# A graph layer whose edge rows come from three sources: five row tiles of each layer fetched by SyncE, one row at a time

## The chip, the cores and the metric

One core of one Trainium2 chip runs the whole program: four graph layers and a closing layer norm. The metric is the device time of one execution in microseconds (us), the median of three. Differences under about 0.3% can't be told from no change by it.

## The reference

There are 1250 nodes with 512 features and 40000 edges, sorted by destination. `x`, the layer's input, and the weights are float32.

```python
for l in range(4):
    e = edge_attr @ We + be                       # [E, 512], edge_attr is [E, 1]
    m = relu(x[src] + e)                          # one row of x for every edge
    agg = segment_sum(m, dst)                     # back to [N, 512]
    h = ((1.0 + eps) * x + agg) @ W1 + b1
    h = relu(batchnorm(h) * gamma + beta)         # statistics over the nodes
    x = relu(h @ W2 + b2)
out = layernorm(x_input + x)
```

## The kernel before, in words

A *tile* is 128 edges. The nodes make 10 blocks of 128 (`BLOCKS`), and each block is given 32 tiles (`STEP`; the last block has 25). The 32 tiles of a block are worked on as 8 *quads* of 4, numbered 0 to 7. `rows` is a ring of 32 slots, a slot for a tile of one block, so a slot is filled again for the next block once its quad has been summed.

For each tile the kernel needs the 128 rows of the node table that `src` names. They come from one of these sources:

- **GpSimd gathers.** One indirect DMA for a tile brings 128 rows of 2 KB from the table in HBM to a slot of `rows` (`gather_quad`, L543; `gather_early`, L570, for the first twelve tiles of a layer, which start while the table is still being written).
- **TensorE tiles.** For the quads that `pe_quads(l, i)` names, the last tile of the quad isn't gathered. VectorE makes one-hot matrices of its source numbers (`make_src_onehot`, L882), and TensorE multiplies them with the table that is kept in SBUF in two parts: 2 x 10 products, spread over the places between quads (`shares_of`, `gather_share`, L1395). The result stays in PSUM (`y_ps`).

VectorE then turns the rows of a tile into messages (`messages`, L1012: one instruction for a tile), in the order of the quads, and TensorE sums the messages of a quad (`sum_quad`, L1347). `v_ready[q]` and `quad_summed[q]` carry the two results. After the tenth block come the batch norm and the second product (`dense`, L1519), whose VectorE part adds `b2_bc` (L1216) and makes the next layer's table with `be_bc` (L1257). SyncE writes that table to HBM (L466).

SyncE's program is one list, done in its written order. Before the change, a layer of it is: wait for the end of the former layer (`params_free`), load W1 in layer 0, wait until block 1 is summed (L489), load `b2_bc` and `be_bc` (L490, L491), wait until quad 7 of block 8 is summed, load the four pieces of W2 into slots 28 to 31 of `rows` (L497) as these come free, wait for the batch norm, load the next layer's vectors and W1, write the table. The two bias buffers are read in `dense` alone.

How many tiles go where, before: TensorE computes 27 tiles in layer 0 and 36 in each later layer (135); the early gathers are 12 in each later layer; all others, 286 in layer 0 (19 of them from the input before the table stands) and 265 in each later one, are gathers of L543.

Of the kernel before, what the change touches and what calls it, by code (L numbers as in the profile page):

```python
# [27 lines left out]
def gnn_layers(nc, x_pad, src_t, src_late, dst_t, w_t, We, be, W1, W2, b2, vectors, eps, out):  # L28
    fp32 = mybir.dt.float32
    bf16 = mybir.dt.bfloat16  # L30
    fp32r = mybir.dt.float32r
    i32 = mybir.dt.int32
    ALU = mybir.AluOpType
    ACT = mybir.ActivationFunctionType

    P = 128
    L, D, _ = W1.shape
    C = D // P
    N = out.shape[0]
    BLOCKS = x_pad.shape[0] // P  # L40
# [5 lines left out]
    STEP = 2 * PAIR  # L46
# [12 lines left out]
    table = nc.dram_tensor("node_table", (N + 1, D), fp32, kind="Internal").ap()  # L59
# [26 lines left out]
    STEPS = [FULL] * (BLOCKS - 1) + [FINAL]  # L86


    def pe_quads(l, i):
        if i == BLOCKS - 1:  # L90
            return (1, 4)
        if l == 0 and i < 4:
            return (3, 7) if i else (4, 7)
        if i == 0:
            return (4, 7)
        if l == 0 and i % 2 == 0:
            return (1, 5, 7)
        return (1, 3, 5, 7)

    ON_PE = [[{STEPS[i][q][-1][1] for q in pe_quads(l, i)} for i in range(BLOCKS)] for l in range(L)]  # L100
    PE_TILES = [[(i, q) for i in range(BLOCKS) for q in pe_quads(l, i)] for l in range(L)]
# [48 lines left out]

    SHARES = [shares_of(l) for l in range(L)]
    FROM_X = (0, 1, 2, 3, QUADS - 1)
    ELSEWHERE = [[ON_PE[l][i] | (EARLY_TILES if l and i == 0 else set()) for i in range(BLOCKS)] for l in range(L)]
    LANDINGS = [[[16 * sum(tile not in ELSEWHERE[l][i] for _, tile, _ in quad) for quad in STEPS[i]]
                 for i in range(BLOCKS)] for l in range(L)]

# [6 lines left out]
    with ctx:  # L163
# [3 lines left out]
        def sem(name):  # L167
            return ctx.enter_context(nc.semaphore(name))
# [152 lines left out]
        staged = sem("staged")  # L321
        table_written = [sem(f"table_written{g}") for g in range(len(WRITTEN))]
        zero_written = sem("zero_written")
        early_chain = sem("early_chain")
        early_src_ready = sem("early_src_ready")
        early_landed = {slot: sem(f"early_landed{slot}") for slot in ADD_ORDER}
# [47 lines left out]
        slow_cleared = sem("slow_cleared")  # L374
        slow_u = sem("slow_u")


        def y_stage(b):
            return rows[:, b, :]
# [71 lines left out]
        @block.sync  # L451
        def _(sp):
            sp.dma_start(src_all[:, :], src_t).then_inc(src_loaded, 16)
            sp.dma_start(dst_all[:, :], dst_t).then_inc(dst_loaded, 16)
            sp.dma_start(w_all[:, :], w_t).then_inc(w_loaded, 16)
            sp.dma_start(be_bc[:, :], be[0:1, :].to_broadcast([P, D])).then_inc(be_loaded, 16)
            sp.dma_start(We_bc[:, :], We[0:1, :].to_broadcast([P, D])).then_inc(We_loaded, 16)
            x_blocks = x_pad.rearrange("(b p) d -> p b d", p=P)
            for k in x_order:
                sp.dma_start(x_now[:, 2 * k:2 * k + 2, :], x_blocks[:, 2 * k:2 * k + 2, :]).then_inc(x_loaded[k], 16)  # L460

            sp.dma_start(table[ZERO_ROW:ZERO_ROW + 1, :], x_pad[0:1, :]).then_inc(zero_written, 16)

            def write_block(k, part=slice(0, D)):
                for a, z, n in real_rows(ORDER[k]):
                    sp.dma_start(table[n:n + z - a, part],  # L466
                                 rows[a:z, STEP // 2 + ORDER[k], part]).then_inc(table_written[group_of(k)], 16)


            def load_vectors(l):  # L470
                sp.dma_start(eps_cur[:, :], eps[l:l + 1, :].to_broadcast([P, 1])).then_inc(vectors_loaded, 16)
                sp.dma_start(vec[:, :, :], vectors[l:l + 1, :, :, :].rearrange("o p v c -> p (o v) c")).then_inc(vectors_loaded, 16)

            def load_W1(l):
                sp.dma_start(W1_sb[:, :, :], W1[l:l + 1, :, :].rearrange("o (c p) d -> p (o c) d", p=P)).then_inc(W1_loaded, 16)

            load_vectors(0)
            for k in range(BLOCKS):
                sp.wait_ge(staged, k + 1)
                write_block(k)  # L480
            for l in range(L):

                sp.wait_ge(params_free, 3 * l + 3)
                if l == 0:

                    for g in range(len(WRITTEN)):
                        sp.wait_ge(table_written[g], written_count(g, 1))
                    load_W1(0)
                sp.wait_ge(quad_summed[7], BLOCKS * l + 3)  # L489
                sp.dma_start(b2_bc[:, :], b2[l:l + 1, :].to_broadcast([P, D])).then_inc(added_loaded, 16)  # L490
                sp.dma_start(be_bc[:, :], be[l + 1:l + 2, :].to_broadcast([P, D])).then_inc(added_loaded, 16)  # L491

                sp.wait_ge(quad_summed[7], BLOCKS * (l + 1))
                for c in range(C):
                    if c:
                        sp.wait_ge(quad_summed[c - 1], BLOCKS * (l + 1) + 1)
                    sp.dma_start(W2_sb[:, c, :], W2[l, c * P:(c + 1) * P, :]).then_inc(W2_loaded, 16)  # L497
                sp.wait_ge(bn_ready, len(GROUPS) * (l + 1))
                if l == L - 1:

                    for k in x_order:
                        sp.dma_start(x_now[:, 2 * k:2 * k + 2, :],
                                     x_blocks[:, 2 * k:2 * k + 2, :]).then_inc(x_reloaded[k], 16)
                    for k, b in enumerate(ORDER):

                        sp.wait_ge(ln_ready, k + 1)
                        for a, z, n in real_rows(b):
                            sp.dma_start(out[n:n + z - a, :], rows[a:z, b, :]).then_inc(out_written, 16)
                else:
                    sp.dma_start(We_bc[:, :], We[l + 1:l + 2, :].to_broadcast([P, D])).then_inc(We_loaded, 16)  # L510
                    load_vectors(l + 1)
                    load_W1(l + 1)
                    for k in range(BLOCKS - 1):
                        sp.wait_ge(staged, BLOCKS * (l + 1) + k + 1)
                        write_block(k)
                    sp.wait_ge(half_staged, l + 1)
                    write_block(BLOCKS - 1, HALVES[0])
                    sp.wait_ge(staged, BLOCKS * (l + 2))
                    write_block(BLOCKS - 1, HALVES[1])
            for g in range(len(WRITTEN)):  # L520
                sp.wait_ge(table_written[g], written_count(g, L))
            sp.wait_ge(zero_written, 16)
            sp.wait_ge(out_written, WRITES)
# [301 lines left out]
        def _(dve):  # L825
# [97 lines left out]
                nc.vector.tensor_scalar(place1(i, 0, PLACED), cols_ps[:, 0:PLACED], target[:, 2 * i + 1:2 * i + 2], None,  # L923
                                        ALU.is_equal).then_inc(place_ready, 1)

            for _, group in itertools.groupby(BY_TILE, key=lambda place: place[:2]):
                (tile, _, i, q), steps = (places := list(group))[0], len(places)
                k, t = COLUMNS[i, q], STEP * i + tile
                nc.vector.tensor_copy(src_cols[:, k:k + steps], src_all[:, t:t + 2 * STEP * (steps - 1) + 1:2 * STEP])
                assert [place[2] for place in places] == list(range(i, i + 2 * steps, 2))  # L930
            for slot, k in EARLY_COLUMNS.items():
                tile = SLOT_TILE[slot][0]
                nc.vector.tensor_copy(src_cols[:, k:k + 1], src_all[:, tile:tile + 1])
# [45 lines left out]
            for k in (BLOCKS - 2, BLOCKS - 1):  # L979
                lo_part(dve, nc.vector, k, 0, lo_ready)  # L980

            dve.wait_ge(staged, BLOCKS)
            dve.wait_ge(We_ready, 1)
            dve.sem_inc(params_free, 3)
# [10 lines left out]
            def messages(q, l, i):  # L995

                dve.wait_ge(landed[q], landed_count(q, l, i))
                if l == 0 and i == 0 and q in FROM_X:
                    for slot, tile, _ in STEPS[i][q]:
                        if tile not in ON_PE[l][i]:  # L1000
                            last = nc.vector.tensor_tensor(rows[:, slot, :], be_ps, rows[:, slot, :], ALU.add)
                    last.then_inc(be_added, 1)
                    dve.wait_ge(be_added, FROM_X.index(q) + 1)
                for slot, tile, _ in STEPS[i][q]:
                    t = STEP * i + tile
                    We_of, row = We_ps[:, :], rows[:, slot, :]
                    if tile in ON_PE[l][i]:

                        k = PE_TILES[l].index((i, q))
                        dve.wait_ge(tile_gathered, PE_DONE[l] + k + 1)  # L1010
                        We_of, row = We_bc[:, :], y_ps[k % 2][:, :]
                    last = nc.vector.scalar_tensor_tensor(rows[:, slot, :], We_of, negw_all[:, t:t + 1], row,  # L1012
                                                          ALU.mult, ALU.max)
                last.then_inc(v_ready[q], 1)
# [144 lines left out]
            def slow_edges(l):  # L1159
# [5 lines left out]
                dve.wait_ge(lo_ready, BLOCKS * (l + 1))  # L1165
                for q in FROM_X:
                    dve.wait_ge(landed[q], landed_count(q, 0, 0))
                for q in (0, 1, 2, 7):
                    dve.sem_inc(quad_summed[q], BLOCKS)
                for g in range(len(WRITTEN)):  # L1170
                    dve.wait_ge(table_written[g], written_count(g, l + 1))
                nc.vector.memset(sums, 0.0).then_inc(slow_cleared, 1)
# [417 lines left out]
```

## Time and profile before

| | |
|---|---|
| median of 3 runs | 1584.2 us (1580.6 to 1586.2) |
| the profiled execution | 1585.5 us, of which the span from first to last instruction is 1583.7 |
| TensorE matmul busy | 95% of the span |
| VectorE busy | 85% |
| GpSimd busy | 67%, 1062 table gathers of L543 |
| granted TensorE clock, mean | 0.99 |
| DMA engines busy, mean of the slices | about 0.75 in the edge part of a layer, 0.3 to 0.5 between layers |

An edge part of a layer takes some 335 us and `dense` some 50. A busy share alone doesn't say what is full: GpSimd's 67% counts the instruction, not what lies between two of them, and a matmul's end is modelled. The waits of each engine, by line, say more.

### The profile page before, as it was taken

What the parts mean: (1) busy time and instruction counts of PE and PEld (TensorE: products, weight loads), DVE (VectorE), ACT (ScalarE), POOL (GpSimd) and SP (SyncE); (2) the same over time, 40 slices, a digit from 0 to 9 for tenths busy, and PEclk for the clock granted to TensorE, in tenths of its full rate; (3) what the DMA queues carried; (4) which work ended last, traced back from release to release, by engine and by line L of the source; (5) the groups of instructions that cost most, each with busy time, mean ns of one, the idle gap of its engine ahead of it and who ended that gap; (6) DMA issues with size and microseconds to landing.
All of it is one profiled execution on the core that took longest, in us unless ns stands there. A gap on an engine that the chain in (4) does not pass through costs nothing.

```text
span 1583.7 us, 22055 instructions
## 1 busy us (share of the span) xinstructions
PE 1499.1 (95%) x8599; PEld 940.3 (59%) x8599; DVE 1347.2 (85%) x2239; ACT 283.7 (18%) x658; POOL 1065.7 (67%) x1126
## 2 busy tenths in 40 slices
PE   6699899999889999999989999999998999999998
PEld 5355555656456666666555666666654666666663
DVE  7999889896898788887788888888868888888877
ACT  3011111114401111111611111111170111111114
POOL 6777777772577777777077777777617777777740
PEclk9999999999999999999999999999999999999999
DMA  8777777774577777777377777777737777777753
GB/s 310 219 224 210 210 210 210 210 219 149 179 210 224 211 210 210 210 210 229 108 209 210 224 210 210 210 211 210 221 105 220 210 223 210 211 210 211 209 171 133
DMA packets 107585, 324.72 MB, mean 205 GB/s; under 512 B 20650, under 2 KB 21802, under 8 KB 107476
## 3 DMA queue, kind: packets, MB, share of 16 engines
q0 software_dynamic: 89360, 292.89, 63.8%
q1 hardware_dynamic: 18116, 30.37, 5.6%
q8 instruction: 70, 1.15, 0.3%
q14 instruction: 39, 0.32, 0.1%
HBM read 310.37 MB, written 12.80 MB: 204 GB/s over the span
## 4 chain that ended last, share of the span: by engine, by line
PE 71%; POOL 14%; DVE 8%; issue 5%; DMA 1%; ACT 0%; SPq 0%; DVEq 0%; POOLq 0%; ACTq 0%
PE y_ps L1395 31%; PE pair_ps L1347 14%; POOL rows L543 14%; PE y_ps L1519 8%; PE h_ps L1466 7%; DVE rows L1012 5%; PE uT_ps L1453 2%; PE uT_ps L1446 2%; PE uT_ps L1439 1%; PE uT_ps L1429 1%; DVE src_onehot L882 1%; PE y_ps L1418 1%; PE y_ps L1530 1%; DMA node_table<-rows 1%; PE y_ps L1477 1%
## 5 line engine op out<-in xcount | busy, mean ns | idle before, releaser
L543 POOL DMA_INDIRECT rows<-node_table,src_all x1062 | 1006.3, 948 | 329.8 <-issue 323.4
L1012 DVE SCALAR_TENSOR_TENSOR rows<-We_ps,negw_all,rows 128x512 f32<-128x512 f32 x1117 | 756.4, 742 | 41.7 <-DMA rows<-node_table,src_all 40.5
L1395 PE MATMUL y_ps<-table_parts,src_onehot 128*128 128x512 f32 x2700 | 708.1, 407 | 14.1 <-DVE src_onehot L882 14.1
L1395 PEld LDWEIGHTS y_ps<-table_parts,src_onehot 128*128 128x128 f32 x2700 | 490.3, 190 | 266.8 <-issue 157.6
L1347 PE MATMUL pair_ps<-rows,onehot 128*32 128x512 f32 x2504 | 339.9, 611 | 52.9 <-DVE rows L1012 52.7
L882 DVE TENSOR_TENSOR src_onehot<-y_ps,src_bc 128x1280 fp32r<-128x1280 f32 x135 | 199.9, 1483 | 0.0
L1012 DVE SCALAR_TENSOR_TENSOR rows<-We_bc,negw_all,y_ps 128x512 f32<-128x512 f32 x135 | 100.0, 741 | 111.0 <-PE y_ps L1395 110.6
L673 ACT COPY pair_sb<-pair_ps 128x512 f32<-128x512 f32 x80 | 47.0, 588 | 653.1 <-PE pair_ps L1347 653.1
L1466 PEld LDWEIGHTS h_ps<-uT,W_sb 128*128 128x128 f32 x1184 | 135.2, 192 | 31.7 <-issue 31.7
L1347 PEld LDWEIGHTS pair_ps<-rows,onehot 128*32 128x32 f32 x2504 | 51.1, 108 | 161.1 <-issue 121.1
L1466 PE MATMUL h_ps<-uT,W_sb 128*128 128x128 f32 x1184 | 142.7, 278 | 0.0
L1519 PE MATMUL y_ps<-rows,hT 128*128 128x512 f32 x288 | 124.2, 592 | 0.0
L570 POOL DMA_INDIRECT rows<-node_table,early_src x36 | 37.4, 1040 | 126.1 <-DMA node_table<-rows 116.5
L679 ACT COPY uT<-uT_ps 128x512 f32<-128x512 f32 x40 | 23.5, 587 | 455.2 <-PE uT_ps L1453 455.2
L1519 PEld LDWEIGHTS y_ps<-rows,hT 128*128 128x128 f32 x288 | 54.7, 190 | 67.3 <-issue 57.4
L753 ACT ACTIVATE hT<-hT,bn_bias,bn_scale 128x128 f32<-128x128 f32 x160 | 65.7, 481 | 6.9 <-DVE bn_bias L1053 6.9
L686 ACT ACTIVATE hT<-h_ps,vec 128x128 f32<-128x128 f32 x144 | 41.3, 372 | 99.1 <-PE h_ps L1466 99.1
L1453 PEld LDWEIGHTS uT_ps<-place,pair_sb 128*128 128x128 f32 x320 | 38.7, 191 | 31.7 <-issue 30.2
L876 DVE TENSOR_TENSOR onehot<-y_ps,local_all 128x512 f32<-128x512 f32 x80 | 53.6, 670 | 1.1 <-issue 0.8
L1216 DVE TENSOR_TENSOR rows<-y_ps,b_bc 128x512 f32<-128x512 f32 x36 | 24.8, 689 | 31.6 <-PE y_ps L1519 31.6
L1446 PE MATMUL uT_ps<-place,pair_sb 128*128 128x96 f32 x320 | 45.1, 285 | 0.0
L1453 PE MATMUL uT_ps<-place,pair_sb 128*128 128x64 f32 x320 | 44.2, 281 | 0.1
(132 smaller groups left out, 794.2 us busy)
## 6 DMA issues: line engine op xcount, KB each, us to landing
rows<-node_table,src_all POOLq DMA_INDIRECT x1062, 3.7
node_table<-rows SPq DMA_DIRECT2D x29, 256.0 KB, 3.7
x_now<-x_pad SPq DMA_DIRECT2D x10, 512.0 KB, 6.8
W_sb<-W SPq DMA_DIRECT2D x4, 1024.0 KB, 5.4
rows<-W SPq DMA_DIRECT2D x16, 256.0 KB
out<-rows SPq DMA_DIRECT2D x8, 256.0 KB
node_table<-rows SPq DMA_DIRECT2D x8, 224.0 KB
be_bc<-be SPq DMA_DIRECT2D x5, 256.0 KB, 5.5
```

The source lines that it names most:

```text
L543: nc.gpsimd.indirect_dma_start(rows[:, slot, :], None, source, bass.IndirectOffsetOnAxis(places[:, t:t + 1], 0)).then_inc(landed[q], 16)
L673: nc.scalar.copy(pair_sb[:, h, :], pair_ps[h][:, :]).then_inc(pair_copied[h], 1)
L753: nc.scalar.activation(hT[:, c, at:at + P], hT[:, c, at:at + P], ACT.Relu, bias=bn_bias[:, c:c + 1], scale=bn_scale[:, c:c + 1]).then_inc( ...
L876: return nc.vector.tensor_tensor(to, cols_ps[:, 0:WIN].unsqueeze(1).to_broadcast([P, tiles, WIN]), local_all[:, at:at + tiles].unsqueeze(2 ...
L882: nc.vector.tensor_tensor(src_onehot[:, k % 2, :, :], node_ps.unsqueeze(2).to_broadcast([P, BLOCKS, P]), src_column(at).to_broadcast([P, B ...
L1012: last = nc.vector.scalar_tensor_tensor(rows[:, slot, :], We_of, negw_all[:, t:t + 1], row, ALU.mult, ALU.max)
L1347: last = nc.tensor.matmul(pair_ps[h][WIN * win:WIN * (win + 1), :], onehot[:, h, tile - h * PAIR, :], rows[:, slot, :], start=t in firsts, ...
L1395: last = nc.tensor.matmul(y_ps[k % 2][:, :], src_onehot[:, k % 2, b, :], table_parts[:, part, b, :], start=(part, b) == PRODUCTS[0], stop= ...
L1446: nc.tensor.matmul(uT_ps[:, c, 0:PLACED], pair_sb[:, 0, f], place0(i), start=False, stop=False, skip_group_check=True)
L1453: last = nc.tensor.matmul(uT_ps[:, c, HALF:P], pair_sb[:, 1, c * P:(c + 1) * P], place1(i, 0, HALF), start=False, stop=True, skip_group_ch ...
L1466: last = nc.tensor.matmul(last_h(c) if apart else h_ps[:, c, :], W1_sb[:, k, c * P:(c + 1) * P], uT[:, k, :], start=(k == 0), stop=(k == C ...
L1519: last = nc.tensor.matmul(y_ps[m % 3][:, :], hT[:, c, at:at + P], W2_sb[:, c, :], start=(c == 0), stop=(c == C - 1))
```

## The change

Tile 31, the last tile of quad 7, of the blocks 1, 3, 5, 7 and 8 (`BY_ROW`) is now fetched by SyncE in every layer. For each of its 128 rows SyncE issues one DMA of 2 KB, whose place in the table is a register's value. The numbers are put in an unused corner of `hT` at the start (five small DMAs) and VectorE multiplies them once by the bytes of a row. SyncE loads them into registers sixteen at a time, 8 loads for a tile. The rows go to `be_bc` and `b2_bc` in turn, since these are free until `dense`. The third and later tiles wait until their buffer's tile before has landed and has been read (`v_ready[7]` of its block). VectorE waits for `rows_landed` ahead of that tile, and the loads of the two biases move from after block 1 to after quad 6 of the last block.

`pe_quads` changes with it. In a block of `BY_ROW` the TensorE tile of quad 7 goes to quad 6, and block 8 has one TensorE tile fewer. In each later layer TensorE has 35 tiles in place of 36 and GpSimd 261 gathers of L543 in place of 265; in layer 0 it is 25 in place of 27 and 283 in place of 286. In all that is 5 TensorE tiles and 15 gathers fewer, and 20 tiles or 2560 row DMAs on SyncE.

```diff
+    BY_ROW = [1, 3, 5, 7, 8]
+    ROW_TILE = STEP - 1
+    AT_ONCE = 16
+    ROW_BYTES = 4 * D
+    ROW_GUARD, ROW_PIECE = 192, 32
     def pe_quads(l, i):
         if l == 0 and i < 4:
-            return (3, 7) if i else (4, 7)
+            return (3, 6 if i in BY_ROW else 7) if i else (4, 7)
         if i == 0:
             return (4, 7)
-        if l == 0 and i % 2 == 0:
-            return (1, 5, 7)
-        return (1, 3, 5, 7)
+        if i == BLOCKS - 2:
+            return (1, 3, 5) if l else (1, 5)
+        if i in BY_ROW:
+            return (1, 3, 5, 6) if l or i > BLOCKS // 2 else (1, 3, 5)
+        return (1, 3, 5, 7) if l else (1, 5, 7)
...
+        row_buffers = [be_bc, b2_bc]
+        def row_numbers(m):
+            return hT[m:m + 1, :, ROW_GUARD:ROW_GUARD + ROW_PIECE].bitcast(i32)
+        def rows_count(l, m):
+            return 16 * P * (l * len(BY_ROW[m % 2::2]) + m // 2 + 1)
...
+            table_bytes = table[:, :].bitcast(u8).rearrange("(o n) d -> o (n d)", o=1)
+            def load_rows(m):
+                for c in range(C):
+                    for a in range(0, ROW_PIECE, AT_ONCE):
+                        _, places = nc.values_load_multi_w_load_instructions(
+                            row_numbers(m)[:, c, a:a + AT_ONCE], engines=[mybir.EngineType.SP],
+                            min_val=0, max_val=(N - 1) * ROW_BYTES,
+                            skip_runtime_bounds_check_because="src holds numbers of nodes")
+                        for k, place_of in enumerate(places):
+                            p = ROW_PIECE * c + a + k
+                            sp.dma_start(row_buffers[m % 2][p:p + 1, :].bitcast(u8),
+                                         table_bytes[:, bass.ds(place_of, ROW_BYTES)]).then_inc(rows_landed[m % 2], 16)
             load_vectors(0)
+            sp.wait_ge(cleared, 1)
+            for m, i in enumerate(BY_ROW):
+                sp.dma_start(row_numbers(m), src_late.bitcast(i32)[:, P * i:P * (i + 1)].rearrange(
+                    "o (c k) -> o c k", c=C)).then_inc(row_numbers_loaded, 16)
...
-                sp.wait_ge(quad_summed[7], BLOCKS * l + 3)
-                sp.dma_start(b2_bc[:, :], b2[l:l + 1, :].to_broadcast([P, D])).then_inc(added_loaded, 16)
-                sp.dma_start(be_bc[:, :], be[l + 1:l + 2, :].to_broadcast([P, D])).then_inc(added_loaded, 16)
+                if l:
+                    for g in range(len(WRITTEN)):
+                        sp.wait_ge(table_written[g], written_count(g, l + 1))
+                else:
+                    sp.wait_ge(row_places_ready, 1)
+                for m, i in enumerate(BY_ROW):
+                    if m > 1:
+                        sp.wait_ge(rows_landed[m % 2], rows_count(l, m - 2))
+                        sp.wait_ge(v_ready[7], BLOCKS * l + BY_ROW[m - 2] + 1)
+                    load_rows(m)
                 sp.wait_ge(quad_summed[7], BLOCKS * (l + 1))
                 for c in range(C):
                     ...   # W2, as before
+                sp.wait_ge(quad_summed[6], BLOCKS * (l + 1) + 1)
+                for m in range(len(BY_ROW) - 2, len(BY_ROW)):
+                    sp.wait_ge(rows_landed[m % 2], rows_count(l, m))
+                sp.dma_start(b2_bc[:, :], b2[l:l + 1, :].to_broadcast([P, D])).then_inc(added_loaded, 16)
+                sp.dma_start(be_bc[:, :], be[l + 1:l + 2, :].to_broadcast([P, D])).then_inc(added_loaded, 16)
...
+            dve.wait_ge(row_numbers_loaded, 16 * len(BY_ROW))
+            places = hT[0:len(BY_ROW), :, ROW_GUARD:ROW_GUARD + ROW_PIECE].bitcast(i32)
+            nc.vector.tensor_scalar(places, places, float(ROW_BYTES), None, ALU.mult).then_inc(row_places_ready, 1)
...
+                    if i in BY_ROW and tile == ROW_TILE:
+                        m = BY_ROW.index(i)
+                        dve.wait_ge(rows_landed[m % 2], rows_count(l, m))
+                        row = row_buffers[m % 2][:, :]
```

## Rows read from the trace of the kernel before

**Rows 1.** The costliest groups of the page: busy us, mean ns, idle before.
```profile
L543 POOL DMA_INDIRECT rows<-node_table,src_all x1062 | 1006.3, 948 | 329.8 <-issue 323.4
L1395 PE MATMUL y_ps<-table_parts,src_onehot 128*128 128x512 f32 x2700 | 708.1, 407 | 14.1 <-DVE src_onehot L882 14.1
```

**Rows 2.** All waits: engine, line, releaser: us, times, longest.
```profile
POOL rows L543 <- issue: 328.9, 1079, 0.3
```

**Rows 3.** Waits of PE, then of DVE, in layer 1's edge part, 423 to 756.
```profile
PE pair_ps L1347 <- DVE rows L1012: 5.2, 4, 2.1
DVE rows L1012 <- PE y_ps L1395: 34.9, 15, 4.1
DVE rows L1012 <- DMA rows<-node_table,src_all: 6.2, 7, 2.8
```

**Rows 4.** Timeline, end of layer 1's edge part: start us, us, what.
```profile
738.14 12.30 SPq L497 DMA_DIRECT2D rows<-W  x4
755.64 0.95 POOL L543 DMA_INDIRECT rows<-node_table,src_all  x1 [0.30 <-issue]
768.91 31.06 PE L1519 MATMUL y_ps<-rows,hT 128*128 128x512 f32 x72
```

**Rows 5.** Timeline, beginning of layer 1's edge part.
```profile
415.04 3.24 SPq L466 DMA_DIRECT2D node_table<-rows  x3
492.04 0.74 DVE L1012 SCALAR_TENSOR_TENSOR rows<-We_bc,negw_all,y_ps 128x512 f32<-128x512 f32 x1
```

**Rows 6.** SyncE's DMA issues, by line: duration ns min/median/max, first and last start.
```profile
L490 SPq DMA_DIRECT2D b_bc<-b x4: 332/333/333, 104.9 to 1269.1; - x4
L491 SPq DMA_DIRECT2D be_bc<-be x4: 428/438/443, 105.2 to 1269.5; - x4
L462 SPq DMA_DIRECT2D node_table<-x_pad x1: 952/952/952, 6.2 to 6.2; - x1
```

**Rows 7.** Timeline, SyncE: a bias load (495.79) and the next, then a two-row write.
```profile
495.79 0.33 SPq L490 DMA_DIRECT2D b_bc<-b  x1
496.17 0.44 SPq L491 DMA_DIRECT2D be_bc<-be  x1
...
1555.01 0.29 SPq L508 DMA_DIRECT2D out<-rows  x1
```

**Rows 8.** Timeline, each engine's first instruction after it loads one register.
```profile
29.56 0.69 DVE L876 TENSOR_TENSOR onehot<-y_ps,local_all 128x512 f32<-128x512 f32 x1 [0.78 <-issue]
31.94 0.20 ACT L704 ACTIVATE eps<-eps_cur 128x1 f32<-128x1 f32 x1 [0.57 <-issue]
```

**Rows 9.** The page's DMA packets by size, and GpSimd's queue: packets, MB, share.
```profile
DMA packets 107585, 324.72 MB, mean 205 GB/s; under 512 B 20650, under 2 KB 21802, under 8 KB 107476
...
q0 software_dynamic: 89360, 292.89, 63.8%
```

**Rows 10.** DMA, 772.1 to 777.4 (weight loads alone), then 1545 to 1554 (input reload).
```profile
DMA packets 809, 1.04 MB, mean 196 GB/s; under 512 B 304, under 2 KB 304, under 8 KB 809
q1 hardware_dynamic: 809, 1.04, 66.5%
...
q1 hardware_dynamic: 1359, 2.62, 80.2%
```

**Rows 11.** DMA queues, 14 to 24: gathers beside SyncE's loads and table writes.
```profile
DMA packets 1955, 3.95 MB, mean 395 GB/s; under 512 B 536, under 2 KB 536, under 8 KB 1955
q0 software_dynamic: 630, 2.07, 52.9%
q1 hardware_dynamic: 1325, 1.88, 51.8%
```

**Rows 12.** Gathers and median us to landing, 200 to 300, then 105 to 112.
```profile
rows<-node_table,src_all POOLq DMA_INDIRECT x80, 3.7
...
rows<-node_table,src_all POOLq DMA_INDIRECT x6, 4.5
```

**Rows 13.** `be_bc`: time to landing; then layer 1's last quads and first use of `b2_bc`.
```profile
DMA to landing us min/median/max: 4.2/5.5/5.7
...
759.82 1.91 PE L1347 MATMUL pair_ps<-rows,onehot 128*32 128x512 f32 x12
...
776.05 0.69 DVE L1216 TENSOR_TENSOR rows<-y_ps,b_bc 128x512 f32<-128x512 f32 x1 [3.90 <-PE y_ps L1519]
```

More of the change, by code:

```diff
@@ L32, in gnn_layers @@
     i32 = mybir.dt.int32
+    u8 = mybir.dt.uint8
     ALU = mybir.AluOpType
@@ L152, in gnn_layers @@
     FROM_X = (0, 1, 2, 3, QUADS - 1)
-    ELSEWHERE = [[ON_PE[l][i] | (EARLY_TILES if l and i == 0 else set()) for i in range(BLOCKS)] for l in range(L)]
+    ELSEWHERE = [[ON_PE[l][i] | (EARLY_TILES if l and i == 0 else set()) | ({ROW_TILE} if i in BY_ROW else set())
+                  for i in range(BLOCKS)] for l in range(L)]
     LANDINGS = [[[16 * sum(tile not in ELSEWHERE[l][i] for _, tile, _ in quad) for quad in STEPS[i]]
@@ L323, in gnn_layers @@
         zero_written = sem("zero_written")
+        row_numbers_loaded = sem("row_numbers_loaded")
+        row_places_ready = sem("row_places_ready")
+        rows_landed = [sem(f"rows_landed{k}") for k in range(2)]
         early_chain = sem("early_chain")
@@ L924, in make_place @@
                                         ALU.is_equal).then_inc(place_ready, 1)
-            for _, group in itertools.groupby(BY_TILE, key=lambda place: place[:2]):
-                (tile, _, i, q), steps = (places := list(group))[0], len(places)
+            first = 0
+            while first < len(BY_TILE):
+                tile, _, i, q = BY_TILE[first]
+                steps = 1
+                while BY_TILE[first + steps:first + steps + 1] and BY_TILE[first + steps][0::2] == (tile, i + 2 * steps):
+                    steps += 1
                 k, t = COLUMNS[i, q], STEP * i + tile
                 nc.vector.tensor_copy(src_cols[:, k:k + steps], src_all[:, t:t + 2 * STEP * (steps - 1) + 1:2 * STEP])
-                assert [place[2] for place in places] == list(range(i, i + 2 * steps, 2))
+                first += steps
             for slot, k in EARLY_COLUMNS.items():
@@ L1167, in slow_edges @@
                     dve.wait_ge(landed[q], landed_count(q, 0, 0))
-                for q in (0, 1, 2, 7):
+                for q in (0, 1, 2, 6, 7):
                     dve.sem_inc(quad_summed[q], BLOCKS)
+                dve.sem_inc(v_ready[7], BLOCKS)
                 for g in range(len(WRITTEN)):
```

## The prediction, made before the changed kernel ran

> **What bounds the kernel now.** I read the costliest groups first, then the waits, then the timeline at both ends of an edge part. GpSimd looks idle for a third of the span, but all of its idle time before a table gather is "issue" [rows 1, 2]: 0.30 us behind each of 1079 gathers, with no buffer or transfer behind it. A gather therefore costs 948 + 305 = 1.253 us, and the chain of 265 gathers of a later layer (332 us) never stands still. TensorE is as full: in layer 1 it waits 5.2 us for messages [rows 3], while VectorE waits 34.9 us for TensorE's tiles and only 6.2 us for gathers. So VectorE has slack, and GpSimd and TensorE end almost together. The last gather begins at 755.64, and the second product begins 13.3 us later [rows 4]. To shorten a layer, both engines must lose work.
>
> **What is removed.** GpSimd loses 4 gathers in each of three layers and 3 in layer 0: 4 x 1.253 = 5.0 us, 3 x 1.253 = 3.8 us, in all 18.8 us. TensorE loses 5 tiles of 20 products. 2700 products take 708.1 us [rows 1], so a tile takes 5.24 us: 5.2 us in a later layer, 10.5 in layer 0, in all 26.2 us. The smaller of the two counts in each layer, 18.8 us. VectorE loses five one-hot matrices, which its slack makes worthless.
>
> **What is added off the critical path.** The five loads of row numbers at the start and VectorE's one multiplication of 5 x 128 numbers are small: I take 0.25 us for the latter, on the path to layer 0's first message. VectorE's `rows_landed` wait costs nothing if the tile is there. Behind it on VectorE stand all later messages, and TensorE's sums wait for these.
>
> **What is moved.** The two bias loads leave the middle of the layer for its end, after quad 6 of the last block. In layer 1 the last sums begin at 759.82, and `b2_bc` is first used at 776.05 [rows 13]. Both issues take about 0.8 us [rows 7] and the slower load lands in at most 5.7 us, so it lands near 767.5 and leaves some 8 us. They are ahead of SyncE's wait for the batch norm and delay nothing. Were that cover gone, each us late would cost one us in a layer. TensorE's tile of quad 7 goes to quad 6, so its 20 products fall between two sums instead of in two halves: VectorE may wait up to 5.2 us there, four times a layer. I cost that at nothing, because TensorE itself doesn't stand still while VectorE waits, and VectorE already waits 34.9 us for it [rows 3].
>
> **The disputed cost: SyncE's time for a tile, T.** SyncE can begin a layer when the table is written. In layer 1 the last writes are issued by 418.3 [rows 5]; with about 3.7 us to land that is 422. Its fifth tile is read last in block 8. In the kernel before, that quad's sum releases the W2 loads at 738.14 [rows 4], 316 us after the start. Less 2 us for message and sums, 5 us for the shorter layer and 3 us for the last landing, five tiles must be issued within 306 us: T up to 61 us. At T = 62.2 us the gain is gone. (The first tile is needed at 492.04 [rows 5], 70 us after the start, and is less strict.)
>
> T is 128 issues and 8 loads of sixteen registers. An issue: SyncE's short ones take 0.29 us (a two-row write) and 0.33 us, and 0.44 us where one follows another of 128 rows; about 0.04 us lies between [rows 6, 7]. The only one-row issue took 0.95 us, but it stood behind 2.5 MB of input loads [rows 6]. The pitch is thus 0.33 to 0.48 us, and worse if 0.95 were its own cost. I take 0.37, near the short issues, since a row makes few packets: 47.4 us for a tile. A register load is not in the trace. One register, with a branch and several waits, fits in the 0.57 us ahead of ScalarE's and the 0.78 us ahead of VectorE's first instruction [rows 8]. Sixteen cost between almost nothing and 16 x 0.57 = 9.1 us; I take two of these gaps, 1.2 us, as one fetch with something for its length: 9.6 us for a tile. T = 57 us, five are 285 us, and 21 us are left. The ends are 42 us and 134 us, so this is a near thing.
>
> The profiled execution took 1585.5 us; less 18.8, plus 0.25, and 1 us for gathers that land later beside the rows, it would take 1568. The median lies 1.3 us below the profiled execution, so **1567 us**, 1.1% less.
>
> **The rivals.**
>
> *SyncE is late (slower).* If the issues follow each other at the bias pair's pitch of 0.48 us, T = 61.4 + 8 x 0.57 = 66 us. The fifth tile then comes 330 - 306 = 24 us late in each layer. TensorE's program has the tiles of block 9 behind that sum, so nothing of them is done meanwhile, and the delay counts in full: 1567 + 4 x 24 = 1663 us. It decides from T = 62.2 us. For it: each back-to-back pair of large issues shows that pitch. Against it: the two-row write was as close behind its neighbour and took 0.29 us [rows 7].
>
> *Each of the sixteen registers is fetched for itself (much slower).* If each costs half of the 0.57 us, a load is 4.6 us and T = 84 us: 1567 + 4 x 114 = 2023 us. Nothing in the trace excludes it. The Trainium skill, "Runtime: NRT & Kernel Launch", Instruction fetch mechanics, says about 200 ns for each register even in bulk. By its figure the load would be an estimated 3.2 us, T 73 us and the time 1803 us. No run here shows it yet.
>
> *The row DMAs fill the DMA engines (about no change).* GpSimd's 89360 packets are 80 for each of 1117 gathers, 16 of them small [rows 9]. Of the 2778 other packets under 512 bytes, SyncE's remaining DMAs explain 2746; the 32 left over fit the one-row DMA, in sixteen pieces of 128 bytes and sixteen completions. From two windows without gathers, 505 packets of 2 KB and 304 small ones took 56.4 us of engine time, 1280 and 79 took 115.5 us [rows 10]; that gives 88 ns and 40 ns. A row would take 32 x 40 ns = 1.3 us of engine time every 0.45 us, 18% of sixteen engines beside the gathers' 74%. Against harm: two queues together reach 104.7%, at 395 GB/s [rows 11]. For it: beside the bias loads a gather lands in 4.5 us, not 3.7 [rows 12]. If the gathers came to be paced by the engines, 1.3% more on each of 1064 at 1.253 us takes back 17 us: 1584 us. The Trainium skill, "DMA: Bandwidth & Descriptors", Specifications, warns that below 512 bytes a DMA reads, modifies and writes. If that doubled the sixteen data pieces, an estimate is 27% in place of 18%, still within the sum that rows 11 show.
>
> *TensorE's closer products hold it up (smaller gain).* A stall of 1 us in each of the four blocks of a layer takes back 4 us of 5 in three layers if GpSimd then waits too; about half of it is more likely, 1575 us.
>
> **How the numbers follow.** Differences under 0.3% (4.8 us) can't be told from none. The forecast (T under 61 us) has 0.59, SyncE late 0.19, registers one by one 0.06, full DMA engines 0.08, the smaller gain 0.06, and T between 61 and 62.2, about no change, 0.02. Faster: 0.59 + 0.06 = 0.65; same: 0.10; slower: 0.25. The forecast's own range is 1558 (TensorE's 26 us counts in full) to 1577. To leave out no more than 2 in 10, the range must reach into the late SyncE: at T = 65 us it is 1567 + 4 x 19 = 1643. I give 1558 to 1643.
>
> **What would show it.** In the profile of the changed kernel: SyncE's pitch of row issues and the gap at each sixteenth (right: under 0.40 us and about 1.2 us); the time from a layer's first row to its 640th (right: under 306 us); VectorE's wait for `rows_landed` (right: none; late: at block 8 only); the gathers still 1.253 us apart and landing within 4.5 us; the last gather of a layer 5.0 us earlier against its first; the biases landed before the first product's end. A wait of VectorE at row tiles, or a gather pitch above 1.27 us, would make the prediction wrong.

## The result: 0.4% slower, and the profile after

The changed kernel takes 1591.0 us (1589.5 to 1593.1, 13 runs) where the kernel before takes 1585.7 us (1580.6 to 1589.1, 13 runs): a ratio of 1.0037, with an interval of 1.0027 to 1.0047. The forecast was 1567 us and faster. The time lies within the range of 1558 to 1643 us, but by luck: the range reached that far for a late SyncE, and SyncE was not late.

In the lines below, PE is TensorE, DVE VectorE, POOL GpSimd and SPq SyncE; `b_bc` stands for `b2_bc`. First the disputed cost. This is SyncE's work of layer 1 in the timeline (start us, length us), and the two kinds of instruction by line (ns min/median/max):

```profile
419.27 51.28 SPq L511 DMA_DIRECT2D be_bc<-node_table  x128
471.91 51.37 SPq L511 DMA_DIRECT2D b_bc<-node_table  x128
524.64 51.14 SPq L511 DMA_DIRECT2D be_bc<-node_table  x128
577.14 51.09 SPq L511 DMA_DIRECT2D b_bc<-node_table  x128
634.39 50.99 SPq L511 DMA_DIRECT2D be_bc<-node_table  x128
...
L511 SPq DMA_DIRECT2D be_bc<-node_table x1536: 227/228/316, 36.8 to 1464.0; - x192
...
L505 SPq TENSOR_LOAD <-hT x160: 1134/1235/1403, 35.5 to 1457.8; - x160
```

A tile takes 52.6 us from its first row to the next tile's first (the fifth tile starts later, since it waits until its buffer is free). A row issue takes 0.228 us, a pitch of 0.322 us with the register move ahead of it, and a load of sixteen registers 1.24 us. The fifth tile is fetched by 685, some 50 us before it is read. No wait of VectorE for these rows is in the trace. GpSimd is relieved too, and this is the end of layer 1's edge part, to be held against [rows 4] (GpSimd's last gather, then the second product):

```profile
746.51 0.95 POOL L597 DMA_INDIRECT rows<-node_table,src_all  x1 [0.30 <-issue]
...
767.94 1.45 PE L1587 MATMUL y_ps<-rows,hT 128*128 128x512 f32 x3
```

The last gather begins 9.1 us earlier than in [rows 4], of which 4.2 come from layer 0, and the product only 1.0 us. Between them lie 21.4 us where it was 13.3. So the gathers gave what was forecast, and something else now ends the layer. The waits in the same stretch as [rows 3], 423 to 756, show what (us, times, longest):

```profile
PE pair_ps L1415 <- DVE rows L1079: 10.7, 14, 2.1
DVE rows L1079 <- PE y_ps L1463: 43.2, 20, 4.1
```

In this stretch VectorE no longer waits for a gather at all, but 8.3 us longer for TensorE's tiles, and TensorE waits for VectorE's messages 14 times and 10.7 us, where it was 4 times and 5.2 us. Where in a layer this happens is told by the start of each block, which is VectorE's first `onehot` instruction of the block (L876 before, L930 after). The differences of these starts are the times of the blocks. Here are the starts of blocks 1 and 2 of layer 2, before and then after:

```profile
847.33 0.68 DVE L876 TENSOR_TENSOR onehot<-y_ps,local_all 128x512 f32<-128x512 f32 x1
...
880.51 0.68 DVE L876 TENSOR_TENSOR onehot<-y_ps,local_all 128x512 f32<-128x512 f32 x1
```
```profile
846.35 0.68 DVE L930 TENSOR_TENSOR onehot<-y_ps,local_all 128x512 f32<-128x512 f32 x1
...
881.30 0.68 DVE L930 TENSOR_TENSOR onehot<-y_ps,local_all 128x512 f32<-128x512 f32 x1
```

Block 1 took 33.18 us and takes 34.95 us. Layer 2 stands for the layers 1 to 3, whose blocks 1 to 8 agree within 0.05 us; block 9 is reckoned to the second product's start:

| kernel, layer 2 | 1 | 2 | 3 | 4 | 5 | 6 | 7 | 8 | 9 |
|---|---|---|---|---|---|---|---|---|---|
| before | 33.18 | 34.62 | 34.64 | 34.62 | 34.63 | 34.64 | 34.62 | 34.63 | 32.41 |
| after | 34.95 | 34.07 | 36.40 | 34.07 | 36.38 | 34.08 | 36.38 | 32.67 | 31.83 |

Each of the blocks 1, 3, 5 and 7 is 1.76 us longer, and each of 2, 4 and 6 is 0.55 us shorter: together 5.4 us lost. Block 8, with a TensorE tile fewer, and block 9 are together 2.5 us shorter. Of this, 0.55 us is what the block behind a longer one gives back anyway (in e2_move_alone below, block 8 has all its TensorE tiles and takes 34.07 us). So the four pairs lose 1.2 us each, 4.8 us, and the missing tile gives 2.0 us. The layer is 2.8 us longer. Over the four layers, the second product begins 4.2 us earlier in layer 0, and then 3.2, 2.8 and 2.3 us are lost: the 4.2 us by which the span grew. The granted TensorE clock is not the cause: from 440 to 750 it is 0.99 before and 1.00 after, the upper level (2.4 GHz) in both.

The timeline of VectorE and TensorE in block 1 of layer 1 shows one of these blocks:

```profile
480.44 0.75 DVE L1079 SCALAR_TENSOR_TENSOR rows<-We_bc,negw_all,y_ps 128x512 f32<-128x512 f32 x1 [4.08 <-PE y_ps L1463]
481.11 1.48 DVE L936 TENSOR_TENSOR src_onehot<-y_ps,src_bc 128x1280 fp32r<-128x1280 f32 x1
481.33 4.86 PE L1463 MATMUL y_ps<-table_parts,src_onehot 128*128 128x512 f32 x20
482.51 2.06 DVE L1079 SCALAR_TENSOR_TENSOR rows<-We_ps,negw_all,rows 128x512 f32<-128x512 f32 x3
486.12 1.07 PE L1415 MATMUL pair_ps<-rows,onehot 128*32 128x512 f32 x8
486.23 0.75 DVE L1079 SCALAR_TENSOR_TENSOR rows<-We_bc,negw_all,y_ps 128x512 f32<-128x512 f32 x1 [1.66 <-PE y_ps L1463]
486.89 1.48 DVE L936 TENSOR_TENSOR src_onehot<-y_ps,src_bc 128x1280 fp32r<-128x1280 f32 x1
...
489.44 2.06 DVE L1079 SCALAR_TENSOR_TENSOR rows<-We_ps,negw_all,rows 128x512 f32<-128x512 f32 x3
...
491.41 0.74 DVE L1079 SCALAR_TENSOR_TENSOR rows<-We_ps,negw_all,be_bc 128x512 f32<-128x512 f32 x1
492.07 0.68 DVE L930 TENSOR_TENSOR onehot<-y_ps,local_all 128x512 f32<-128x512 f32 x1
...
492.21 1.06 PE L1415 MATMUL pair_ps<-rows,onehot 128*32 128x512 f32 x8 [0.62 <-DVE rows L1079]
...
495.53 1.07 PE L1415 MATMUL pair_ps<-rows,onehot 128*32 128x512 f32 x8 [0.43 <-DVE rows L1079]
```

The same place in the kernel before, from the wait at quad 5 to the sum of quad 7 (the message of quad 7's TensorE tile, at 492.04, is in [rows 5]):

```profile
484.23 0.75 DVE L1012 SCALAR_TENSOR_TENSOR rows<-We_bc,negw_all,y_ps 128x512 f32<-128x512 f32 x1 [4.11 <-PE y_ps L1395]
...
492.69 1.48 DVE L882 TENSOR_TENSOR src_onehot<-y_ps,src_bc 128x1280 fp32r<-128x1280 f32 x1
...
494.61 1.06 PE L1347 MATMUL pair_ps<-rows,onehot 128*32 128x512 f32 x8
```

In the changed kernel TensorE makes its 20 products in one go (481.33), and VectorE waits 1.66 us for them at quad 6. Behind that message comes a one-hot matrix of 1.48 us (486.89), which the old order had behind quad 7's messages (492.69), where TensorE's tile was. Only then, and behind three short instructions that the old order has there too, come quad 7's messages. TensorE gets there first and waits 0.62 us, and 0.43 us at the next quad. These 1.05 us make most of the 1.2 us that such a block and the next lose together.

### The profile page after: what moved, and what is told of

Read it like the earlier page. It is cut to its first block, busy times and chain, and to the rows that moved or that the text cites. A ratio compares the mean times of both kernels' runs of the same rounds, so it can differ in the third digit from the quotient of the medians.

```text
span 1587.9 us, 27141 instructions
## 1 busy us (share of the span) xinstructions
PE 1481.2 (93%) x8497; PEld 921.1 (58%) x8497; DVE 1340.0 (84%) x2235; ACT 283.4 (18%) x658; POOL 1051.8 (66%) x1111
## 2 busy tenths in 40 slices
DMA packets 111584, 326.35 MB, mean 206 GB/s; under 512 B 23010, under 2 KB 24162, under 8 KB 111436
## 3 DMA queue, kind: packets, MB, share of 16 engines
q1 hardware_dynamic: 23276, 35.62, 6.9%
## 4 chain that ended last, share of the span: by engine, by line
PE 61%; DVE 16%; POOL 15%; issue 6%; DMA 2%; SPq 0%; ACT 0%; DVEq 0%; POOLq 0%; ACTq 0%
PE y_ps L1463 25%; POOL rows L597 15%; PE pair_ps L1415 11%; DVE rows L1079 10%; PE y_ps L1587 8%; PE h_ps L1534 7%; DVE src_onehot L936 2%; PE uT_ps L1521 2%; PE uT_ps L1514 2%; PE uT_ps L1507 1%; PE uT_ps L1497 1%; DMA x_now<-x_pad 1%; PE y_ps L1486 1%; PE y_ps L1598 1%; DVE onehot L930 1%
## 5 line engine op out<-in xcount | busy, mean ns | idle before, releaser
L597 POOL DMA_INDIRECT rows<-node_table,src_all x1047 | 992.1, 948 | 325.3 <-issue 325.3
L1079 DVE SCALAR_TENSOR_TENSOR rows<-We_ps,negw_all,rows 128x512 f32<-128x512 f32 x1102 | 745.5, 741 | 24.8 <-DMA rows<-node_table,src_all 24.3
L1463 PE MATMUL y_ps<-table_parts,src_onehot 128*128 128x512 f32 x2600 | 687.2, 409 | 14.1 <-DVE src_onehot L936 14.1
L1463 PEld LDWEIGHTS y_ps<-table_parts,src_onehot 128*128 128x128 f32 x2600 | 472.1, 191 | 263.4 <-issue 158.0
L1079 DVE SCALAR_TENSOR_TENSOR rows<-We_bc,negw_all,y_ps 128x512 f32<-128x512 f32 x130 | 96.5, 742 | 133.8 <-PE y_ps L1463 133.7
L936 DVE TENSOR_TENSOR src_onehot<-y_ps,src_bc 128x1280 fp32r<-128x1280 f32 x130 | 192.5, 1483 | 0.0
L930 DVE TENSOR_TENSOR onehot<-y_ps,local_all 128x512 f32<-128x512 f32 x80 | 53.6, 670 | 1.1 <-issue 0.7
```

The source lines that it names most:

```text
L597: nc.gpsimd.indirect_dma_start(rows[:, slot, :], None, source, bass.IndirectOffsetOnAxis(places[:, t:t + 1], 0)).then_inc(landed[q], 16)
L930: return nc.vector.tensor_tensor(to, cols_ps[:, 0:WIN].unsqueeze(1).to_broadcast([P, tiles, WIN]), local_all[:, at:at + tiles].unsqueeze(2 ...
L936: nc.vector.tensor_tensor(src_onehot[:, k % 2, :, :], node_ps.unsqueeze(2).to_broadcast([P, BLOCKS, P]), src_column(at).to_broadcast([P, B ...
L1463: last = nc.tensor.matmul(y_ps[k % 2][:, :], src_onehot[:, k % 2, b, :], table_parts[:, part, b, :], start=(part, b) == PRODUCTS[0], stop= ...
```

## The experiments

Theory 1 says that the move of TensorE's tile from quad 7 to quad 6 costs the time. Its rivals are SyncE's row traffic (theory 2), and the message from the row buffer (theory 3). Each ratio is to runs of the kernel before that were made beside the experiment's. The blocks of layer 2 in each experiment (e4_four_a_load follows in the text):

| kernel, layer 2 | 1 | 2 | 3 | 4 | 5 | 6 | 7 | 8 | 9 |
|---|---|---|---|---|---|---|---|---|---|
| e1_quad7 | 33.19 | 34.62 | 34.64 | 34.62 | 34.63 | 34.64 | 34.62 | 33.23 | 31.83 |
| e2_move_alone | 34.94 | 34.06 | 36.40 | 34.08 | 36.37 | 34.08 | 36.40 | 34.07 | 32.42 |
| e3_rows_alone | 33.18 | 34.62 | 34.64 | 34.62 | 34.63 | 34.64 | 34.62 | 34.62 | 32.41 |
| e5_quad5_gone | 33.19 | 34.62 | 34.64 | 34.62 | 34.63 | 34.64 | 34.62 | 29.90 | 33.09 |
| e6_onehot_later | 33.54 | 34.26 | 35.00 | 34.26 | 34.99 | 34.29 | 34.98 | 32.87 | 31.86 |

**TensorE's tile back in quad 7 (e1_quad7).**

```diff
+    def pe_tile(i, q):
+        return STEPS[i][q][-2 if q == 7 and i in BY_ROW else -1][1]
...
-            return (3, 6 if i in BY_ROW else 7) if i else (4, 7)
+            return (3, 7) if i else (4, 7)
...
-            return (1, 3, 5, 6) if l or i > BLOCKS // 2 else (1, 3, 5)
+            return (1, 3, 5, 7) if l or i > BLOCKS // 2 else (1, 3, 5)
```

> The changed kernel with one thing put back: TensorE's tile of the blocks 1, 3, 5 and 7 is again in quad 7 (its third tile, the row tile stays its fourth), so its 20 products are again in two halves between sums. Counts of tiles, gathers and row DMAs are those of the changed kernel. Theory 1 (the move to quad 6 makes VectorE wait, and then TensorE): each pair of blocks loses its extra 1.19 us, four pairs in three layers, 14 us less than the changed kernel: about 1577 us, ratio to the kernel before 0.9945, blocks 1 to 7 at 34.63 us each. Theory 2 (SyncE's row traffic costs the time): as the changed kernel, 1591 us, ratio 1.0035. Theory 3 (VectorE's message from the row buffer is what is late): 1591 us too.

Measured: 1577.3 us, ratio 0.9947 (0.9934 to 0.9960). The blocks 1 to 7 are back at their old times, though the rows are fetched and used as in the changed kernel, so theories 2 and 3 are out for this loss. With the same tiles, gathers and rows, 13.7 us hang on which quad holds TensorE's tile in four blocks.

**The move alone, without SyncE's rows (e2_move_alone).**

```diff
+    MOVED = (1, 3, 5, 7)
...
-            return (3, 7) if i else (4, 7)
+            return (3, 6 if i in MOVED else 7) if i else (4, 7)
...
-        return (1, 3, 5, 7)
+        return (1, 3, 5, 6) if i in MOVED else (1, 3, 5, 7)
```

> The kernel before with one part of the change alone: in the blocks 1, 3, 5 and 7 TensorE's tile of quad 7 goes to quad 6, and tile 31 is gathered by GpSimd in its place. Nothing is fetched by SyncE; counts of gathers and TensorE tiles are those of the kernel before. Theory 1 (the move): 4 x 1.2 us slower in each of three layers, about 1600 us, ratio 1.009, the four blocks at some 36.4 us and the ones behind them at 34.1. Theories 2 and 3 (row traffic, row message): as the kernel before, 1586 us, ratio 1.000.

Measured: 1599.9 us, ratio 1.0095 (1.0081 to 1.0110). The blocks 1 to 7 show the pattern of the changed kernel to 0.03 us. The waits of PE and DVE in 430 to 740 of this kernel, and then of the kernel before:

```profile
PE pair_ps L1353 <- DVE rows L1018: 8.8, 12, 1.5
DVE rows L1018 <- PE y_ps L1401: 42.1, 19, 4.1
```
```profile
PE pair_ps L1347 <- DVE rows L1012: 3.1, 3, 1.2
DVE rows L1012 <- PE y_ps L1395: 34.1, 14, 4.1
```

Nothing of the rows is in this kernel, so the stalls belong to the move.

**SyncE's rows alone (e3_rows_alone).** The diff is against the changed kernel: the rows are fetched and waited for, but not used; `pe_quads` and the gathers are those of before.

```diff
-        | ({ROW_TILE} if i in BY_ROW else set())
...
-                        row = row_buffers[m % 2][:, :]
```

> The kernel before with SyncE's 2560 row DMAs and the later bias loads added and nothing taken away: the rows are fetched and waited for, but not used, and tile 31 comes from TensorE or GpSimd as before. Theory 1: SyncE's work lies beside the rest, about 1586 us, ratio within 0.998 to 1.002. Theory 2 (row traffic costs the time): the 18.8 us that the gathers gave and 5 us more, about 1610 us, ratio 1.015. Theory 3: 1586 us.

Measured: 1586.7 us, ratio 1.0006 (0.9997 to 1.0014). The blocks are those of before. The DMA queues from 423 to 745 in this kernel (packets, MB, share), and then in the kernel before:

```profile
q0 software_dynamic: 20580, 67.46, 71.4%
q1 hardware_dynamic: 1556, 1.82, 1.9%
```
```profile
q0 software_dynamic: 20540, 67.33, 72.8%
q1 hardware_dynamic: 571, 1.04, 0.9%
```

The 288 packets of the two bias loads have left this stretch; without them SyncE's queue has 1273 packets more, two for each of some 636 rows, nearly all of a layer's five tiles. SyncE's share of the engines is one point higher in all, and the gathers' queue carries no less. The row traffic costs nothing that can be measured here, at most some 2 us by the interval.

**The missing tile of block 8 taken from quad 5 (e5_quad5_gone).** In the changed kernel, block 8 lacks a tile of 5.2 us but is only 2.0 us shorter. There VectorE waits 3.33 us for TensorE's tile of quad 5, and has a full row of work from then on, with TensorE waiting for it:

```profile
727.63 0.75 DVE L1079 SCALAR_TENSOR_TENSOR rows<-We_bc,negw_all,y_ps 128x512 f32<-128x512 f32 x1 [3.33 <-PE y_ps L1463]
728.29 1.48 DVE L936 TENSOR_TENSOR src_onehot<-y_ps,src_bc 128x1280 fp32r<-128x1280 f32 x1
...
736.24 1.06 PE L1415 MATMUL pair_ps<-rows,onehot 128*32 128x512 f32 x8 [1.35 <-DVE rows L1079]
...
739.56 1.06 PE L1415 MATMUL pair_ps<-rows,onehot 128*32 128x512 f32 x8 [0.88 <-DVE rows L1079]
```

```diff
         if i == BLOCKS - 2:              # in e1_quad7
-            return (1, 3, 5) if l else (1, 5)
+            return (1, 3, 7) if l else (1, 7)
```

> As e1_quad7, and in block 8 TensorE's missing tile is that of quad 5 in place of quad 7 (layer 0 likewise). Counts as in the changed kernel. Theory 1 (VectorE is let go late at quad 5 of block 8, where it waits 3.3 us for TensorE's tile, and is the bound from there to block 9): the missing tile now gives its 5.2 us in place of some 2.5, three layers, 8 us less than e1_quad7: about 1569 us, ratio 0.9895. If VectorE is not the bound there, it is as e1_quad7, 1577 us.

Measured: 1569.0 us, ratio 0.9895 (0.9881 to 0.9910): faster than both kernels. Block 8 takes 29.90 us, 4.7 less than before. A wait of VectorE for a gather in block 9 of layer 1, the last gather of the layer, and the second product in this kernel:

```profile
735.79 2.72 DVE L1082 SCALAR_TENSOR_TENSOR rows<-We_ps,negw_all,rows 128x512 f32<-128x512 f32 x4 [1.16 <-DMA rows<-node_table,src_all]
...
747.23 0.95 POOL L600 DMA_INDIRECT rows<-node_table,src_all  x1 [0.30 <-issue]
...
761.23 1.02 PE L1590 MATMUL y_ps<-rows,hT 128*128 128x512 f32 x2
```

The last gather and the product are 14.0 us apart, near the 13.3 of [rows 4], and VectorE waits for a gather again: the gathers end the layer. From one layer's second product to the next it is 4.1, 3.6 and 4.6 us less than before, of the 5.0 that the gathers gave. The run doesn't tell how much of this is VectorE's earlier release and how much the one-hot matrix that also leaves its place behind quad 5.

**The one-hot matrix made later (e6_onehot_later).** TensorE's tile stays in quad 6. This run separates VectorE's 1.66 us wait from the one-hot matrix behind it.

```diff
-                        if q in pe_quads(l, i):
-                            k = PE_TILES[l].index((i, q)) + 2
+                        late = [(i, q)] if q in pe_quads(l, i) and q != 6 else []
+                        if q == 0 and i and 6 in pe_quads(l, i - 1):
+                            late.append((i - 1, 6))
+                        for of in late:
+                            k = PE_TILES[l].index(of) + 2
```

> The changed kernel, TensorE's tile still in quad 6, with one instruction of VectorE moved: the one-hot matrices (1.48 us) that follow quad 6's messages in the blocks 1, 3, 5 and 7 are made behind quad 0 of the next block, ahead of their use. If what TensorE waits for is this one-hot matrix ahead of quad 7's messages, the stalls of 0.62 and 0.43 us go and the four blocks come back to 34.6 to 34.9 us: 14 us less than the changed kernel, about 1577 us, ratio 0.9945. If it is VectorE's wait of 1.66 us for the twenty products in one place, little changes: 1588 to 1591 us, ratio 1.002 to 1.004.

Measured: 1576.5 us, ratio 0.9951 (0.9938 to 0.9965). The same place in its timeline:

```profile
485.40 0.75 DVE L1079 SCALAR_TENSOR_TENSOR rows<-We_bc,negw_all,y_ps 128x512 f32<-128x512 f32 x1 [1.66 <-PE y_ps L1466]
...
489.19 0.74 DVE L1079 SCALAR_TENSOR_TENSOR rows<-We_ps,negw_all,be_bc 128x512 f32<-128x512 f32 x1
...
490.69 1.07 PE L1418 MATMUL pair_ps<-rows,onehot 128*32 128x512 f32 x8
...
493.08 1.48 DVE L936 TENSOR_TENSOR src_onehot<-y_ps,src_bc 128x1280 fp32r<-128x1280 f32 x1
...
493.50 1.06 PE L1418 MATMUL pair_ps<-rows,onehot 128*32 128x512 f32 x8
```

The 1.66 us wait is still there, and TensorE waits for nothing, at quad 7 and at the next sum: the row message is done at 489.93, and its sum begins at 490.69. The pairs of blocks take their old time, though the single blocks keep a small swing (35.0 and 34.3 us, where 34.6 to 34.9 were expected). So the wait for TensorE alone was bearable, as forecast. One instruction of 1.48 us behind it, ahead of quad 7's messages, made the loss. No run takes the wait away and leaves the one-hot matrix there. As an estimate, VectorE would then be 1.66 us earlier, more than the 1.05 us that TensorE waited, and nothing would be lost either: it takes the two in a row.

**Four row numbers a load (e4_four_a_load).**

```diff
-    AT_ONCE = 16
+    AT_ONCE = 4
```

> The changed kernel with four row numbers a load in place of sixteen: 32 loads for a tile in place of 8. A load of sixteen took 1.24 us and a row issue 0.322 us, 41.2 us for 128. If a load's cost lies in its registers, one of four takes about 0.3 us, a tile 51 us, and the time stays at 1591 us. If it lies in the fetch, one of four takes about 1.2 us, a tile 80 us, five tiles 400 us where some 306 are to be had: VectorE waits for the fifth tile in block 8 for some 90 us in each layer, and the time is about 1591 + 4 x 94 = 1967 us.

Measured, a single run: 1598.0 us, between the two expectations. The loads by line (ns min/median/max), and one wait of VectorE:

```profile
L505 SPq TENSOR_LOAD <-hT x640: 459/562/742, 35.0 to 1516.0; - x160
...
DVE rows L1079 <- DMA be_bc<-node_table: 8.7, 1, 8.7
```

A load of four takes 0.56 us and one of sixteen 1.24 us. Split into a fixed part and a part for each register, these two sizes give about 0.34 us and 0.056 us. A tile takes some 63 us. Layer 0, which has the earliest deadline, then waits 8.7 us for its fifth tile and ends 8.3 us later than in the changed kernel (its second product begins at 386.6 in place of 378.3); the other layers lose nothing against the changed kernel. That is the late SyncE of the prediction's rival, at its edge and in one layer. Sixteen a load are what keeps the tile at 52.6 us.

## Why the prediction was wrong, point by point

- **What bounds the kernel** was right as far as it went: GpSimd and TensorE end together. What was missed is that VectorE is a third bound in places. Its 34.9 us of waiting [rows 3] was taken for slack that could be spent anywhere. But its longest waits, 4.1 us a time, stand at quad 5's tile (484.23 before and 480.44 after, in the timelines above). In the changed kernel the only wait behind that one, up to the next block, is the 1.66 us at quad 6.
- **What is removed** was sized rightly: the last gather of a layer came 5.0 us earlier than layer 0's gain alone would make it, and layer 0 gained 4.2 us where 3.8 were forecast. In layers 1 to 3 of the changed kernel the gathers were not the bound, so their 5.0 us didn't count. The small terms, 0.25 us for the multiplication and 1 us for later gathers, are below what the runs can tell.
- **SyncE's time for a tile**: forecast 57 us, measured 52.6 us. The issue pitch was 0.322 us for 0.37, the load 1.24 us for 1.2. That step, which had most of the doubt, came out right, and neither late rival came true. The load's size was in part luck: its 1.2 us was a guess of two gaps of 0.57 us, and the runs show a fixed part of 0.34 us with 0.056 us for each register. The figure of the Trainium skill, "Runtime: NRT & Kernel Launch", Instruction fetch mechanics, of about 200 ns for each register, is not what this load showed: the two sizes give 56 ns.
- **The moved bias loads** were rightly costed at nothing. In layer 0 they are issued at 370.3 and 370.6 and land in at most 4.5 us; the first use is at 385.5, some 10 us later.
- **The step that failed** is the one on the tile moved to quad 6: "I cost that at nothing, because TensorE itself doesn't stand still while VectorE waits". Of the move, only the products were counted, and not the other instruction that goes with it: the one-hot matrix of the tile after next, which VectorE makes behind the message of each TensorE tile. It moved ahead of quad 7's messages. The wait for the products was harmless by itself (e6_onehot_later), the moved one-hot matrix behind it was not. The price was 1.2 us for each of four blocks in three layers, 14 us; taking the move back gave 13.7 us (e1_quad7), and the move alone cost 13.6 us (e2_move_alone, 1599.9 against 1586.3).
- **The second mis-sized term** is block 8's missing tile, taken at 5.2 us. Where it was taken out, at quad 7, it gave 2.0 us with block 9 (in e1_quad7, which is free of the move, 33.23 and 31.83 in place of 34.63 and 32.41). From its release at quad 5 VectorE had no more room. Taken out at quad 5, the tile gave 4.7 us in block 8. A layer thus lost 4.8 and gained 2.0 where a gain of 5.0 was forecast: 7.8 us in each of three layers, 23 of the 24 us between forecast and measurement.
- **The rivals.** The one on TensorE's closer products had the right place at a chance of 0.06. Its stall of 1 us a block is what the timeline shows (1.05 us), but it should have been worked out from VectorE's order after quad 5 and not halved. Nor is its sum right: all of 3 x 4 us makes 1579, and half of it 1573, not 1575. The full DMA engines fell with e3_rows_alone: the rival gave a row 32 packets and 18% of the engines, and a row was two packets, with one point of share in all.

The forecast of 1567 us for a kernel with these counts of tiles is nearly what e5_quad5_gone takes, 1569.0 us; the counts were nearly right, the places were not.

## What to carry to other kernels

When a step is moved, list every instruction that moves with it on every engine, and write the waiting engine's order out from its last release to its next deadline. Waiting time of an engine is slack only up to the point where it is released; what follows a late release may be as tight as the bound. Where the counts balance and the time doesn't follow, compare the lengths of the repeating blocks: a pattern that repeats to 0.05 us points to the place of the loss faster than the totals do.

## What the runs showed of the hardware

- A one-row DMA with a register's address took SyncE 0.228 us, less than any issue in [rows 6] and [rows 7] (0.29 to 0.95 us), at a pitch of 0.322 us.
- A row moved as one packet and one completion, not as the thirty-two small packets that were inferred from [rows 9]: SyncE's queue went from 18116 packets to 23276, which is two for each of 2560 rows and 40 for the five loads of row numbers. The packets under 512 bytes went from 20650 to 23010: 2560 and 40 more, and 16 fewer for each of the 15 gathers that went.
- A register load from SBUF took SyncE 0.56 us for four registers and 1.24 us for sixteen, which splits into about 0.34 us and 0.056 us for each register.
